# The first stage of a decoder layer: full autocorrelation replaced by a bound from part of the spectrum

### What is the reference?

```python
def _L0_attn_ref(x):
    f = jnp.fft.rfft(x[:, None], axis=-1)
    corr = jnp.fft.irfft(f * jnp.conj(f), n=L, axis=-1)          # circular autocorrelation of a row
    weights, delay = jax.lax.top_k(corr, 7)                      # int(log(2048)) = 7
    tmp_corr = jax.nn.softmax(weights, axis=-1)
    # sum over the 7 delays of x shifted by the delay, weighted by the softmax
    ...
x = _layernorm(x + _L0_attn_ref(x), axis=-1)                     # stage "a" (and "g") of the kernel: h1
x = _layernorm(x + _L0_xattn_ref(x, ...), axis=-1)               # stages b to e
x = _layernorm(x + _L0_ffn_ref(x, ...), axis=-1)                 # stage f
# x is drawn as -0.0003929 + 0.9999 * jax.random.normal(...)
```

### Which lines change?

Stage a becomes `pass_guard`. GpSimd folds a row of 2048 into 512 values (frequencies 1, 9, 17, ... of the spectrum), with five operations, and a sixth forms the differences of the row with itself 256 apart. TensorE transposes once per tile, and for groups of four tiles makes 16 products of 512 columns and 8 of 256. From the partial power spectrum come 128 lags and the squared size of their complex sums, from which a lower bound on C(0)-C(lag) for every lag follows. `x` is loaded once per tile into eight buffers, and the layernorm reads the same buffer; xn has four. All loops over tiles are unrolled. The largest eight of each row are no longer found or stored; the general path (stage g), run only if the flag is set, now finds exact correlations on VectorE. The flag stays in SBUF; the cross-partition reduction is a product with a column of ones. Stages b to f are unchanged.

```diff
-def pass_autocorrelation(nc, sem, x_twice, forward, inv_even, inv_odd, nyquist, h1, top_v, top_i,
-                         flag_out):
+def pass_guard(nc, sem, x_twice, forward, inverse, h1, flag_int):
+    GT = 4
+    GROUPS = TILES // GT
+    NX, NO = 8, 4
+    Q = D // 8
...
+            load(0), load(1)
+            sp.dma_start(fwd[:], forward).then_inc(forward_in, 16)
+            sp.dma_start(inv[:], inverse).then_inc(inverse_in, 16)
+            for t in range(2, NX):
+                load(t)
+            for t in range(TILES):
+                store(t)
+                if t + NX < TILES:
+                    load(t + NX)
...
+            def fold(t):
+                s = Steps(pool, fold_steps, t, 4)
+                row = x[:, t % NX, :]
+                pool.wait_ge(x_in[t % NX], t // NX * 16 + 16)
+                s.done(nc.gpsimd.tensor_tensor(d[:].rearrange("p s n -> p (s n)"), row[:, 0:D // 2], row[:, D // 2:D],
+                                               ALU.subtract))
+                s.settle()
+                s.done(nc.gpsimd.tensor_tensor(e[:, 0, :], d[:, 1, :], d[:, 3, :], ALU.subtract))
+                s.done(nc.gpsimd.tensor_tensor(e[:, 1, :], d[:, 1, :], d[:, 3, :], ALU.add))
+                s.settle()
+                s.done(nc.gpsimd.tensor_scalar(e[:], e[:], float(np.sqrt(0.5)), None, ALU.mult))
+                s.settle()
+                wait(pool, turned, t - 1)
+                nc.gpsimd.tensor_tensor(z[:, t % 2], e[:], d[:, 0:4:2, :], ALU.add).then_inc(folded, 1)
+                wait(pool, near_done, t - 1)
+                nc.gpsimd.tensor_tensor(h[:, t % 2, :], row[:, 0:2 * Q], row[:, Q:3 * Q], ALU.subtract).then_inc(near_ready, 1)
+                pool.wait_ge(folded, t + 1)
+                s.end()
...
+            for g in range(GROUPS):          # TensorE
+                for r in range(GT):
+                    turn(g * GT + r)
                 spectrum(g)
+                if g > 0:
+                    lags(g - 1)
+            lags(GROUPS - 1)
+            pe.wait_ge(other_ready, 1)
+            pe.wait_ge(ones_ready, 1)
+            nc.tensor.matmul(c_ps[0][0:1, 0, 0:1], other[:], ones[:], start=True, stop=True).then_inc(count_ready, 1)
...
+            for g in range(GROUPS):          # ScalarE
+                for r in range(GT):
+                    t = g * GT + r
+                    root(t)
+                    copy_turned(t)
+                    near_square(t)
                 squares(g)
+                if g > 0:
+                    lag_squares(g - 1)
+            lag_squares(GROUPS - 1)
...
+            for g in range(GROUPS):          # VectorE
+                for r in range(GT):
+                    t = g * GT + r
+                    statistics(t)
+                    if t > 0:
+                        apply(t - 1)
+                    if g > 0 and r == 0:
+                        powers(g - 1)
+                    if g > 1 and r == 1:
+                        bounds(g - 2)
+            apply(TILES - 1)
+            powers(GROUPS - 1)
+            bounds(GROUPS - 2)
+            bounds(GROUPS - 1)
+            test()
...
         def flag_set(eng):
-            eng.wait_ge(flag_in, 16)
             alone(eng, spare)
-            return eng.If(eng.value_load(flag_sb[0:1, 0:1], min_val=0, max_val=1) > 0)
+            return eng.If(eng.value_load(flag_int[0:1, 0:1], min_val=0, max_val=P) > 0)
```

More of the change, by code:

```diff
@@ L132, in spread, with guard_constants @@
     return ap.broadcast_to(shape)
[L138 to L163, removed]
+def guard_constants():
+    q = D // 8
+    n, k = np.arange(q, dtype=np.float64), 8 * np.arange(q, dtype=np.float64) + 1
+    angle = TWO_PI * n[:, None] * k[None, :] / D
+    cos, sin = np.cos(angle), np.sin(angle)
+    forward = np.stack([np.concatenate([cos, -sin]), np.concatenate([sin, cos])])
+    forward = forward.reshape(2, 4, P, 2, P).transpose(2, 1, 3, 0, 4)
+    lag = np.arange(1, q // 2 + 1, dtype=np.float64)
+    turn = TWO_PI * k[:, None] * lag[None, :] / D
+    real, imag = np.cos(turn), np.sin(turn)
+    real[:, -1] /= np.cos(np.pi / 8)
+    imag[:, -1] = 1.0
+    inverse = (2.0 / D) * np.concatenate([real, imag], axis=1)
+    inverse = inverse.reshape(2, P, q).transpose(1, 0, 2)
+    return [np.ascontiguousarray(a).astype(np.float32) for a in (forward, inverse)]
 @contextmanager
@@ L230, in pass_autocorrelation @@
[L230 to L235, removed]
+        ones = sb("ones", [P, 1])
+        x = sb("x", [P, NX, D])
+        xn = sb("xn", [P, NO, D])
+        d = sb("d", [P, 4, Q])
+        e = sb("e", [P, 2, Q])
+        z = sb("z", [P, 2, 2, Q])
+        h = sb("h", [P, 2, 2 * Q])
+        zt = sb("zt", [P, 2, 4, GT * P])
@@ new lines, in pass_guard @@
+        sq = sb("sq", [P, 2, 2, GT * P])
+        power = sb("power", [P, 2, GT * P])
+        cs = sb("cs", [P, 2, 2, Q])
+        stats = sb("stats", [P, 2, 4, 6])
+        mv = sb("mv", [P, TILES, 2])
+        var4, std, rstd = sb("var4", [P, TILES]), sb("std", [P, TILES]), sb("rstd", [P, TILES])
+        whole, most = sb("whole", [P, TILES]), sb("most", [P, TILES])
+        near = sb("near", [P, TILES])
+        limit, spare_gap, bad = sb("limit", [P, TILES]), sb("spare_gap", [P, TILES]), sb("bad", [P, 2, TILES])
@@ L236, in pass_autocorrelation @@
+        other = sb("other", [P, 1])
         tp = [ps(f"tp{i}", [P, 4, P]) for i in range(2)]
[L237 to L240, removed]
+        fw = [ps(f"fw{i}", [P, GT * P]) for i in range(4)]
+        c_ps = [ps(f"c_ps{i}", [P, 2, Q]) for i in range(2)]
         forward_in, inverse_in = sem("a_forward_in"), sem("a_inverse_in")
-        ident_zero, ident_ready = sem("a_ident_zero"), sem("a_ident_ready")
@@ L244, in pass_autocorrelation @@
[L244 to L264, removed]
@@ L265, in pass_autocorrelation @@
-        flag_reduced, flag_ready, flag_stored = (
-            sem("a_flag_reduced"), sem("a_flag_ready"), sem("a_flag_stored"))
+        ident_zero, ident_ready, ones_ready = sem("a_ident_zero"), sem("a_ident_ready"), sem("a_ones_ready")
+        x_in = [sem(f"a_x_in{i}") for i in range(NX)]
+        fold_steps, folded, near_ready = sem("a_fold_steps"), sem("a_folded"), sem("a_near_ready")
+        turned, zt_ready = sem("a_turned"), sem("a_zt_ready")
+        fw_ready, sq_ready, power_ready = sem("a_fw_ready"), sem("a_sq_ready"), sem("a_power_ready")
@@ new lines, in pass_guard @@
+        c_ready, cs_ready, whole_ready = sem("a_c_ready"), sem("a_cs_ready"), sem("a_whole_ready")
+        near_done = sem("a_near_done")
+        bound_steps, most_ready = sem("a_bound_steps"), sem("a_most_ready")
+        stat_steps, var_ready, std_ready = sem("a_stat_steps"), sem("a_var_ready"), sem("a_std_ready")
+        ln_steps, xn_ready = sem("a_ln_steps"), sem("a_xn_ready")
+        h1_out = [sem(f"a_h1_out{i}") for i in range(NO)]
+        test_steps, other_ready = sem("a_test_steps"), sem("a_other_ready")
@@ L271, in _ @@
         def _(sp):
[L272 to L309, removed]
+            def load(t):
+                wait(sp, xn_ready, t - NX + 1)
+                alone(sp, spare_sp)
+                wait(sp, folded, t - NX + 1)
+                alone(sp, spare_sp)
+                wait(sp, near_ready, t - NX + 1)
+                alone(sp, spare_sp)
+                sp.dma_start(x[:, t % NX, :], x_twice[t * P:(t + 1) * P, 0:D]).then_inc(x_in[t % NX], 16)
@@ new lines, in store @@
+            def store(t):
+                sp.wait_ge(xn_ready, t + 1)
+                sp.dma_start(h1[t * P:(t + 1) * P, :], xn[:, t % NO, :]).then_inc(h1_out[t % NO], 16)
+            load(0), load(1)
[7 more added lines that the diff above has]
+                    load(t + NX)
@@ L311, in _ @@
+            for i in range(NO):
+                sp.wait_ge(h1_out[i], TILES // NO * 16)
         @block.gpsimd
@@ L313, in _ @@
             identity(nc, pool, ident[:], ident_zero, ident_ready)
[L315 to L340, removed]
-                            last = nc.gpsimd.tensor_tensor(out, low, high, ops[k])
-                            if (i, k) != (1, 1):
-                                s.done(last)
-                    last.then_inc(folded, 1)
-                    pool.wait_ge(folded, g * GROUP + r + 1)
@@ L346, in fold_rows @@
                 s.end()
-            over(pool, GROUPS, [(fold_rows, 0)])
-            pool.wait_ge(other_ready, TILES)
-            nc.gpsimd.partition_all_reduce(flag_all[:], other[:], P, bass.bass_isa.ReduceOp.max).then_inc(flag_reduced, 1)
+            for t in range(TILES):
+                fold(t)
         @block.tensor
@@ L354, in _, with turn @@
             pe.wait_ge(ident_ready, 1)
-            def turn(g, r, b):
-                k = r * 4 + b
-                pe.wait_ge(folded, g * GROUP + r + 1)
-                wait(pe, xt_ready, g * 8 + k - 1)
-                for c in range(CH):
-                    last = nc.tensor.transpose(tp[k % 2][:, c, :], fold[:, r, b, c * P:(c + 1) * P], ident[:])
+            def turn(t):
```

(193 more changed lines are left out.)

162 lines of the change are left out of this document (46 added, 116 removed).

### What did one profiled run look like?

The page is one execution under the profiler, slowest core; times in us unless marked ns, Lnnn a source line. Parts: engine busy times, 40 slices in busy tenths (PEclk is TensorE's granted clock), DMA queues, the critical chain, the costliest instruction groups (busy, mean ns, idle before and its releaser), DMA issues. The chain is left out here.

```text
span 3333.6 us, 39198 instructions
## 1 busy us (share of the span) xinstructions
PE 2657.8 (80%) x12928; PEld 1680.8 (50%) x12928; DVE 1780.7 (53%) x2638; ACT 1248.2 (37%) x2404; POOL 831.2 (25%) x561
## 2 busy tenths in 40 slices
PE   6999868887699999957766799999999207678676
PEld 4666545554588888825545344444444003334332
DVE  2555434544344444457766002444554754888896
ACT  2222144443455555525556102333333322434432
POOL 7566001101212111034442001211222342232230
PEclk9999989998899999967776899999999557889888
DMA  4433233322524422033322601121111366222221
GB/s 176 152 132 137 78 113 98 101 79 70 119 65 96 94 65 65 9 122 126 118 103 101 243 0 47 68 101 75 73 47 69 113 195 126 83 69 71 80 63 76
DMA packets 101583, 318.12 MB, mean 95 GB/s; under 512 B 14133, under 2 KB 38709, under 8 KB 78534
## 3 DMA queue, kind: packets, MB, share of 16 engines
q1 hardware_dynamic: 78742, 245.11, 20.2%
q0 software_dynamic: 22704, 71.32, 9.9%
HBM read 240.76 MB, written 96.60 MB: 101 GB/s over the span
## 5 line engine op out<-in xcount | busy, mean ns | idle before, releaser
L1382 PE MATMUL c_o_ps<-c_v,c_pt 128*128 128x32 f32 x2304 | 299.2, 276 | 1.3 <-ACT c_pt L1408 0.8
L1382 PEld LDWEIGHTS c_o_ps<-c_v,c_pt 128*128 128x128 f32 x2304 | 284.7, 196 | 18.8 <-ACT c_pt L1408 5.3
L1399 ACT ACTIVATE c_p<-c_s,c_nmax 128x128 f32<-128x128 f32 (+7 forms) x256 | 189.8, 742 | 265.3 <-DVE c_nmax L1418 263.2
L2217 DVE TENSOR_TENSOR e_mt<-e_up_ps,e_silu 128x512 f32<-128x512 f32 x64 | 44.3, 691 | 418.0 <-PE e_up_ps L2124 350.6
L1418 DVE TENSOR_REDUCE c_nmax<-c_s 128x1 f32<-128x128 f32 (+7 forms) x256 | 191.6, 753 | 134.6 <-PE c_s L1350 127.5
L2137 PE MATMUL e_out_ps<-e_wo,e_mt 128*128 128x512 f32 x512 | 263.2, 596 | 0.0
L2116 PE MATMUL e_gate_ps<-e_y,e_wg 128*128 (+1 forms) x512 | 234.7, 601 | 21.3 <-DMA e_wu<-in_mlp_up 21.1
L2469 PE MATMUL f_down_ps<-f_wd,f_qit 128*128 128x512 bf16 x512 | 146.3, 453 | 121.0 <-ACT f_qit L2511 81.7
L1604 POOL TENSOR_TENSOR e_drive<-e_od,e_coef 128x1536 f32<-128x1536 f32 x16 | 69.5, 4341 | 686.2 <-DVE e_coef L1585 686.2
L2124 PE MATMUL e_up_ps<-e_y,e_wu 128*128 (+1 forms) x512 | 230.2, 592 | 0.0
L1347 PE MATMUL c_s<-c_k,c_q 128*128 128x512 bf16 (+3 forms) x768 | 172.2, 337 | 44.7 <-DMA c_v<-v 44.7
(11 more groups left out here) (247 smaller groups left out, 5394.2 us busy)
## 6 DMA issues: line engine op xcount, KB each, us to landing
a_xf<-in_x_twice SPq DMA_DIRECT2D x16, 1024.0 KB, 6.4
a_xl<-in_x_twice SPq DMA_DIRECT2D x16, 1024.0 KB, 8.1
h<-a_xn SPq DMA_DIRECT2D x16, 1024.0 KB, 10.6
b_x<-h SPq DMA_DIRECT2D x16, 1024.0 KB, 7.0
c_q<-q_parts POOLq DMA_DIRECT2D x64, 256.0 KB, 9.4
c_k<-k_parts POOLq DMA_DIRECT2D x64, 256.0 KB, 10.1
d_hs<-h SPq DMA_DIRECT2D x16, 1024.0 KB, 6.5
hs<-d_hs SPq DMA_DIRECT2D x16, 1024.0 KB, 8.4
```

The lines of the kernel that those rows point to most:

```text
L1382: last = nc.tensor.matmul(o_ps[i % 2][:, h, :], pt[:, j % 2, c, :], v[:, slot, c, h * HD:(h + 1) * HD], start=(c == 0), stop=(c == i))
L1399: nc.scalar.activation(p[:, j % 4, 0:(i + 1) * P], score_banks(j, 0, (i + 1) * P), ACT.Exp, bias=nmax[:, j % 4:j % 4 + 1], accum_out=sums[ ...
```

### How fast was the old version?

| | value |
|---|---|
| median of 3 runs | 3332.57 us (3327.66 to 3355.57) |
| profiled execution, span | 3333.6 us |
| TensorE matmul, busy | 2657.8 us (80%) |
| VectorE, busy | 1780.7 us (53%) |
| ScalarE, busy | 1248.2 us (37%) |
| GpSimd, busy | 831.2 us (25%) |
| first instruction of stage b | 429.45 us after the start |

### What did the forecast say?

GpSimd was taken to bound the new stage a: first tile at 7 us, 131 us of folding, a 19 us tail and a branch of some 5 us put stage b near 162 us, 267 earlier: 3066 us, range 3042 to 3094.

### What happened to the run time?

New time over old: 0.926, so faster.

| | before | after |
|---|---|---|
| median of 4 runs | 3330.2 us | 3089.15 us (3081.59 to 3117.61) |
| ratio of times | | 0.926, 95% interval 0.920 to 0.932 |
| profiled execution, span | 3333.6 us | 3088.8 us |
| first instruction of stage b | 429.45 us | 187.62 us |
| TensorE matmul, busy in the span | 2657.8 us | 2380.4 us |

A forecast was written before the change was run, and what follows sets the result against it.

The forecast's parts named there:

- the stage and the size: Whole effect lies in stage a: stage b starts near 162 us, 267 us earlier than 429.45.
- TensorE set the old stage: Stage a before the change was bound by TensorE, busy 300 of 325 us in its steady part.
- GpSimd bounds the new stage: In the changed stage a, GpSimd's folding sets the time: 131 us for 16 tiles, VectorE just below at 110 us.
- TensorE's rest: TensorE work left in stage a: 96 products of 512 columns and under and 64 transposes, some 50 us in all.
- the tail of 19 us: Uncovered end of stage a after folding: last transposes, 16 products, squares, lags, bounds and test, about 19 us.
- GpSimd's tile: GpSimd's operations on one tile in stage a, 8.2 us with settling; 9.5 us if slowed further by VectorE.
- The branch over the general path: Between stage a's flag and stage b: some 5 us stay of the 7.9 us before.
- the flag stayed zero: The bound clears every row; a set flag, over 50,000 us on VectorE, was given 1 in 100.
- The loads of x: Stage a's loads, with stores and constants, take about 100 us, below GpSimd's time; first tile in at 7 us.

### Why was the prediction right, and where it missed?

**Right: the stage and the size, at the slow end.** The forecast was 3066 us in a range of 3042 to 3094, from stage b starting near 162 us instead of 429.45. Measured were 3089.15 us and 187.6 us: inside the range by 5 us, with stage b 25.6 us later than forecast. The gain of 241 us is the first stage alone; the rest of the program kept its length (2904.2 and 2901.2 us).

**Right: TensorE set the old stage.** Cutting its work is the main cause of the gain. It was busy 300 of 325 us in the steady part. Over the whole first stage its products and transposes were busy 352.6 us before (2657.8 less 2305.2 in the later stages) and 93.5 us after. With that work left as it was, stage b could hardly have started before some 353 us whatever else was cut, so by this estimate some 165 of the 241.8 us could not be had without cutting it. With about two thirds of its products left out of the kernel before, and GpSimd's fold, VectorE's search of the largest eight and the second load kept, stage b started 93.9 us earlier and the kernel took 0.972 of its time (0.964 to 0.980). The fold cut on top gave 39 more, in one run. The last 109 us came only with the whole change, which also took the search away, cut the products further and made groups of four tiles; how these share it was not measured. In the kernel before, GpSimd waited 93 us for TensorE's transposes, so TensorE's part had to fall for the fold to count; but its products alone are not the whole gain.

**Half right: that GpSimd bounds the new stage.** Its last fold was forecast at 138 us and ended at 149.7; up to there it waited 1.7 us for TensorE and 4.4 us for the first load. But with 23.6 us of its work left out stage b came only 7.9 us earlier: GpSimd then waited 11 us for TensorE's transposes. Another limit stood close behind it, which the prediction did not have.

**Wrong: that TensorE's rest is some 50 us and off the path.** It was 93.5 us, and it stood in a loop: each engine takes its work in order, and TensorE, VectorE and ScalarE waited for each other in turn. A set of forward products takes 16.7 us, the lags behind it 3.6; VectorE is held meanwhile, then needs 17.5 us for powers, bounds and the statistics of the other tiles, and through ScalarE's order the next set waits for the last of these: 38.0 us for four tiles, against 35.9 us for GpSimd's mean. With every forward product done twice, sets grew by 13.6 us, their distance by 13.4, and stage b came 50.1 us later. With VectorE's power sums moved three tiles later, so that it no longer stood waiting for TensorE, stage b came 6.1 us earlier although the last folded tile was ready for TensorE only 1.1 us earlier (147.4 us for 148.5). So the two limits ran almost level, and it was luck for the forecast that the one it had left out was not a longer one.

**Mis-sized: the tail of 19 us.** It took 34.2 us. The main term was 16 products of 512 columns at 0.45 to 0.6 us, 7 to 10 us; they took 16.5. A row's count is of records, and a float32 product has two: 64 products stand as x128. The forecast priced a product like one record, in the tail and in the 50 us alike. Two records in a row take 0.86 us at the full clock (3.43 us for a chain of four products). The Trainium skill, in "FP8 and Floating Point Precision", section "TensorE Precision Notes", says that true FP32 takes four passes through the array. By an estimate from this, with one column a cycle at 2.4 GHz, 512 columns would take 0.853 us; the trace agrees, with 0.86 measured. On top, the second, third and fourth set begin at the lower level of the clock: granted are 0.63, 0.54 and 0.58 over the first 6.3 to 6.4 us of each. (The first set is as long, but its record shows 1.00 throughout; the trace does not say why.) The windows of the changed kernel, the first chain and the rest of the last set:

```profile
154.60:161.00 6.40, 6.36 (x9) 2.78 (x10) 2.72 (x4) 0.60 (x2) 0.00 (x0) 0.58 0.71 288
161.00:171.00 10.00, 10.00 (x24) 4.39 (x24) 0.00 (x0) 1.79 (x3) 0.00 (x0) 1.00 0.07 28
```

TensorE had been idle 5 us and lightly used before that; the granted clock is 0.58 in the mean of these 6.4 us, most of them at 1.2 GHz, and then 1.00, 2.4 GHz. The first chain needs 6.4 us to its first square, the later ones 3.43. Another 4.9 us is the wait for the last copied transposes.

**Small: GpSimd's tile.** Taken at 8.2 us, it was 8.97 in the mean: 12 us over 16 tiles. The terms of the forecast, one operation at 2.4 us and four at 1.5, are 8.4 us before any settling, so part of this was an error in adding. The branch over the general path cost 3.7 us instead of 5. Together, 11.7 us later at the last fold, 15.2 in the tail and 1.3 back make the 25.6 us by which stage b came later than forecast.

**Right: the flag stayed zero.** No row needed the general path, and stage b began 3.7 us after the flag was there. The loads of x held the stage little: VectorE waited 6.4 us for them in all, GpSimd 4.4.

### What carries over to other kernels?

When the work that bounds a stage is cut to a fraction, add up not only each engine's busy time but also the round that the in-order queues make: what stands still behind the products, and what must be done before the next products may start. An engine at half use can have no slack at all; doubling its work shows that in one run, but what less work would bring takes a run of its own, as another engine may stand close behind. Turn a row's count into instructions of the program before multiplying, and take a pause of TensorE into the price of what comes after it.

### What did the runs show of the hardware?

GpSimd and VectorE slow each other. In the changed kernel GpSimd's difference of 256 elements takes 0.72 us alone and 1.70 us beside VectorE's application of the layernorm, and the application itself 1.34 us when it is first and up to 2.10 us when it starts into a GpSimd operation:

```profile
110.83 2.10 DVE L420 TENSOR_SCALAR a_xn<-a_x,a_mv,a_rstd 128x2048 f32<-128x2048 f32 x1
...
111.80 3.33 POOL L284 TENSOR_TENSOR a_d<-a_x 128x1024 f32<-128x1024 f32 x1
```

```profile
142.75 1.34 DVE L420 TENSOR_SCALAR a_xn<-a_x,a_mv,a_rstd 128x2048 f32<-128x2048 f32 x1
142.97 1.70 POOL L287 TENSOR_TENSOR a_e<-a_d 128x256 f32<-128x256 f32 x1
```

The operation of 1024 elements grows from 2.34 to 3.33 us beside it. An undisturbed tile takes 7.94 us (41.59 to 49.53 us), the mean one 8.97, so about 1 us a tile is this contention and the few waits. The Trainium skill, "GPSIMD Engine Reference", section "Specifications", says that the two engines share their interfaces to SBUF and contend when VectorE runs in a two-port mode or reads two inputs from SBUF. The trace fits: VectorE's sum of two inputs of 254 elements takes 0.42 us alone and 2.48 us when it starts beside GpSimd's operation of 1024 elements, while its statistics, with one input, take 0.67 to 0.69 us each wherever they fall. The application has one input too, but passes 2048 elements in 1.34 us, more than one per cycle of the 0.96 GHz that the Trainium skill gives VectorE in "VectorE: DVE Perf Modes", section "Specifications"; that it runs in a two-port mode is concluded from this and not seen.

GpSimd's product with a scalar, with one input, was not cheaper than its sums of two: 1.49 us for 512 elements where VectorE does not disturb it, against 1.26 us. The Trainium skill, "GPSIMD Engine Reference", section "Engine selection", calls GpSimd about twice as slow as VectorE with two inputs and roughly line-rate with one. For two inputs the trace agrees (1.26 us, against 0.68 us for VectorE's power sum of 512 elements where it is undisturbed); for one input it does not, and the measurement decides.
